# Two f16 parts for the long heads' probabilities and values: three f16 products in place of one f32 product

## The chip, the cores and the metric

The kernel runs on all 8 cores of one Trainium2 chip, one batch entry on each, with no exchange between them. The metric is the device time of the slowest core in microseconds (us), from the first to the last instruction and the little that lies around them. In this kernel TensorE multiplies tiles of the on-chip memory SBUF into the accumulator memory PSUM, VectorE and ScalarE work on tiles in both, GpSimd on tiles in SBUF, and SyncE starts most transfers. Each engine works through its own list of instructions in order; they meet at semaphores.

## The reference

A block of four layers on x (8 x 256 x 256) with a context (8 x 1601 x 256). The change touches the first layer alone, an attention with 8 groups of keys and values and 2 query heads for each group, once over the 256 own tokens and once over the 1601 context tokens:

```python
ln_out = _ln(hidden_states, ln_w, ln_b)
qx = _fp8_linear_pertensor(ln_out, wqx, wqx_scale, qx_in_scale).reshape(b, s, g, hpg, d)   # g=8, hpg=2, d=128
qx = _ln(qx, qxln_w, qxln_b)
kvx = jnp.einsum('bsi,oi->bso', cond, w_kv_x)
kx, vx = jnp.split(kvx, 2, axis=-1)
kx = _ln(kx.reshape(b, sc, g, d), kxln_w, kxln_b)
vx = vx.reshape(b, sc, g, d)
# _gqa: softmax(q k^T / sqrt(d)) v
xout = _gqa(qx, kx, vx).reshape(b, s, nh * d)
cat = jnp.concatenate([core, xout], axis=-1)     # core: the same over the own tokens
catq = _div_clamp_fp8(cat, proj_smooth)
```

Behind it follow a mixing layer, a linear attention over the context and a layer with the 102 largest of 1024 features kept for each token.

## The kernel before

**Stages.** Some 125 us load the inputs, split the context into two f16 parts and make the linear attention's context sums; the first group's items run inside this stretch (the loop over t, lines 716 and 1049). Then comes the loop over U (lines 740, 1063, 1481 and 518, for ScalarE, TensorE, VectorE and GpSimd): 8 groups of 5 units. It takes the span from about 127 to 516 us. The rest, some 120 us, is the tail of the other layers.

**Units.** Unit r=0 of a group holds the scores of both own-token heads. Units 1 to 4 are the long ones: two heads times two halves of 128 query rows, each against 1601 keys in 13 tiles (the last of 65 rows). A unit's way: TensorE makes the scores in PSUM (`scores`), VectorE takes the row maximum and scales it (`maxima`, lines 1275 and 1277), ScalarE takes the exp into `xp` with the row sum (`exps`, line 634), TensorE turns `xp` tile by tile into the two PSUM banks `pT` (`turn`), the turned tiles are copied to `pT_cross` in SBUF (`take_turned`), and TensorE multiplies values by `pT_cross` into `pO` (`outputs`, lines 944 to 946; the product itself is line 820). There is one set of score banks, so the next unit's scores wait for the exp (`s_free`).

**Chunks.** The 13 tiles of a unit are turned in four chunks of 4, 4, 4 and 1 tiles, in the banks 0, 1, 0, 1. Chunks 0 and 1 are turned in one call, 2 and 3 in a later one (`which` is 0 or 1), both within the following unit U+1. In a call VectorE copies chunk 1, ScalarE chunks 0, 2 and 3. A bank is free (`t_free`) when its chunk has been copied.

**Items.** While a group runs, TensorE also makes the next group's operands, 17 small items placed by hand in four slots per unit (`ITEMS`, line 68). Items 3 to 9 are the context keys and values, two tiles each (item 9 one): ScalarE evicts the keys to `kn` with a scale and the values to `v32` in f32 (lines 591 and 592). Items 10 to 16 turn normalised queries and keys, which ScalarE splits into f16 with a rest on GpSimd (`low_part`, line 442). An item in slot 2 of units 1 to 4 uses a score bank and waits for the unit's exp.

**Order of one unit U in each list.** TensorE: scores of U, slot 0, outputs, turn chunks 0 and 1 of U-1, slot 1, outputs, slot 2, turn chunks 2 and 3 of U-1, slot 3. ScalarE: slot 0, outputs, chunk copies 0/1 of U-1, exp of U (units 0 and 2: behind slot 1), slot 1, outputs, slot 2, chunk copies 2/3, slot 3, a part of the weights' squares. VectorE: maximum of U, `take_turned(U - 1, 0)`, quantised outputs, in unit 0 the weight scales and a third of the weight split, `probabilities` (waits for the exp; reciprocal and a diagonal), `take_turned(U - 1, 1)`, a third of the weight split in units 1 and 2, `statistics` of queries or keys, quantised outputs, in unit 4 the accumulation of a projection. GpSimd: rounded outputs, `normalise`, `low_part`.

Of the kernel before, what the change touches and what calls it, by code (L numbers as in the profile page):

```python
# [20 lines left out]
F16 = mybir.dt.float16  # L21
U16 = mybir.dt.uint16
U32 = mybir.dt.uint32
ALU = mybir.AluOpType
# [20 lines left out]
VALUES = 3  # L45
TINY = 1e-30
HALF_BIAS = 127 << 22
LH, LD, LF = 16, 16, 64
# [57 lines left out]
def build(nc, x, ctx_t, mask, wg, wp, cols, rows, ident_in, gamma, beta, factors, w_small, wf, wsyn, wout, bv_rows, out):  # L106
    es = ExitStack()
    with es:
# [81 lines left out]
        xp = sb("xp", [P, 2, TP])  # L190
        pT_cross = sb("pT_cross", [P, 2, TT, S])
        pT_self = sb("pT_self", [P, HPG, ST, S])
        mx, nmx = sb("mx", [P, 2, 4]), sb("nmx", [P, 2, 4])
# [83 lines left out]
        nat_in, var_ready, norm_ready = sem("nat_in"), sem("var_ready"), sem("norm_ready")  # L277
        staged, lo_made = sem("staged"), sem("lo_made")

        max_ready, exp_done, p_ready = sem("max_ready"), sem("exp_done"), sem("p_ready")  # L280
# [22 lines left out]
        def turned(u, c):  # L303

            if u == 0:
                return pT[c % 2][:], flat(pT_self[:, c])
            lo, hi = chunks(u)[c]
            m, s = tile_rows(hi - 1), (u - 1) % 2
            return (pT[c % 2][0:m, 0:(hi - lo) * P].rearrange("p (t s) -> p t s", s=P),
                    pT_cross[0:m, (u - 1) // 2, lo:hi, s * P:s * P + P])  # L310

# [62 lines left out]
        def _(sp_):  # L374
# [29 lines left out]

            sp_.wait_ge(lo_made, 7 * NG)
            sp_.dma_start(facs, factors.rearrange("p (r n) -> p r n", r=8)).then_inc(fac_in, 16)
            for n, s in enumerate((1, 0)):
# [5 lines left out]
        def _(pool):  # L413
# [23 lines left out]
            def low_part(j, n):  # L437

                pool.wait_ge(staged, seen.next(staged))
                k = seen.n[id(staged)] - 1  # L440
                o, w = operand(j, n)
                pool.tensor_tensor(o[1], stage[:, k % 2, 0:w], o[0], ALU.subtract).then_inc(lo_made, 1)  # L442

            def round_outputs():
# [65 lines left out]
            pool.tensor_tensor(lroot[:], ltop[:], root_col[:], ALU.pow).then_inc(lroot_ready, 1)  # L510
            normalise(0)
            low_part(0, 10)
            low_part(0, 12)
            normalise(1)
            low_part(0, 11)
            normalise(2)
            low_part(0, 13)
            for U in range(STEPS + 2):
# [3 lines left out]
                if r != 4:  # L522
                    for _ in outputs_done:
                        round_outputs()
                if r == 1 and more:
                    normalise(0)
                for slot in range(4):
                    for n, g in items_at(U, slot):
                        if n >= 10:
                            low_part(g % 2, n)  # L530
                if r == 4:
                    for _ in outputs_done:
                        round_outputs()
# [34 lines left out]
        def _(act):  # L568
# [5 lines left out]
            def item(n, G, slot=0):  # L574
# [12 lines left out]
                elif n < 10:  # L587
                    t = 2 * (n - 3)
                    m, k = (P, 2) if n < 9 else (TAIL, 1)
                    kv_ = bank.rearrange("p (s c) -> p s c", s=2)[0:m, 0:k]  # L590
                    copy(kn[0:m, t:t + k, :], kv_[:, :, 0:D], gsp[0:m, j, 3:4])
                    copy(v32[0:m, G % VALUES, t:t + k, :], kv_[:, :, D:2 * D]).then_inc(free, 1)
                else:

                    c = {10: 0, 11: 1, 12: 2}.get(n, 3)
                    w = operand(j, n)[1]
                    k = seen.next(staged) - 1
                    if k >= 2:
                        act.wait_ge(lo_made, k - 1)
                    act.activation(stage[:, k % 2, 0:w], bank[:, 0:w], ACT.Identity, bias=ln16[:, 4 + c:5 + c],  # L600
                                   scale=ln16[:, c:c + 1]).then_inc(free, 1)
                    act.drain()
                    copy(operand(j, n)[0][0], stage[:, k % 2, 0:w])
                    act.drain().then_inc(staged, 1)  # L604
# [34 lines left out]
            def take_turned(U, which):  # L639
                u = U % UNITS  # L640
                for c in range(len(chunks(u))):
                    if c // 2 == which:
                        full = seen.next(t_full[c % 2])
                        if not turned_by_vector(c):
                            src, dst = turned(u, c)
# [162 lines left out]
        def _(pe):  # L808
# [118 lines left out]
            def outputs(U, late):  # L927
                for g, h, part, after in outputs_at(U):
# [13 lines left out]
                    else:  # L942
                        tiles = {HALF[0]: range(0, TT // 2), HALF[1]: range(TT // 2, TT)}.get(part, range(TT))
                        i = product(pO[:, s0 * P:s1 * P], [(v32[0:tile_rows(t), g % VALUES, t, :],
                                                            pT_cross[0:tile_rows(t), h - 2, t, s0 * P:s1 * P])
                                                           for t in tiles], first=part != HALF[1], last=part != HALF[0])
                        if part not in (HALF[0], TILE[0]):
# [220 lines left out]
        def _(dve):  # L1168
# [47 lines left out]
            def package_scales(p):  # L1216
# [8 lines left out]
                if p < NG:  # L1225
# [3 lines left out]
                    ts(gv[:, 0:1], col["s_v"], winv[:, 0:1], ALU.mult)  # L1229
                    ts(gv[:, 1:2], cinv[:, 0:1], winv[:, 1:2], ALU.mult)  # L1230
                    dve.drain()
# [65 lines left out]
            def take_turned(U, which):  # L1297
                u = U % UNITS
                for c in range(len(chunks(u))):
                    if c // 2 == which:  # L1300
                        full = seen.next(t_full[c % 2])
                        if turned_by_vector(c):
                            src, dst = turned(u, c)
# [380 lines left out]
```

## Time and profile before

| | before |
|---|---|
| time, median of 3 runs (range) | 639.46 us (639.0 to 640.06) |
| profiled execution: time / span of the slowest core | 640.24 us / 638.4 us |
| spans of the 8 cores | 627.4 to 638.4 us |
| ScalarE busy in the span | 377.7 us (59%) |
| GpSimd busy in the span | 297.2 us (47%) |

Busy times are sums of one engine's instructions on the slowest core. The clock TensorE was granted is given as a share of 2.4 GHz. An engine's idle time is written behind the instruction that ended it, with the engine and line that released it.

### The profile page before, as it was taken

The numbers are of one execution on the slowest core, as the hardware profiler recorded it, in microseconds if no ns is written. First come the engines' busy times: TensorE is split into PE (matmuls) and PEld (weight loads), VectorE is DVE, ScalarE is ACT, GpSimd is POOL, SyncE is SP. The second block draws the span as 40 slices with busy tenths as digits, with TensorE's granted clock in tenths as the row PEclk, the third lists the DMA queues.
The fourth block names the chain that finished last, engine by engine and source line by source line (L and its number), as shares of the span: only waits on it lengthen the run. The fifth ranks groups of instructions, "written<-read, shape, count | busy, mean of one in ns | idle before, by whom it ended". The sixth has DMA issues, their size and how long they took to land.

```text
span 638.4 us, 10980 instructions; the slowest of 8 cores (627.4 to 638.4 us)
## 1 busy us (share of the span) xinstructions
PE 536.9 (84%) x3564; PEld 403.2 (63%) x3564; DVE 437.2 (68%) x1211; ACT 377.7 (59%) x714; POOL 297.2 (47%) x526
## 2 busy tenths in 40 slices
PE   0797989988899899989989989989989788867445
PEld 0366878567776777777868868778757666422132
DVE  1847553775878778688688688685676635589466
ACT  1382555568667757857856856865857355255510
POOL 2000145338547547627718727745753516334450
PEclk9996999799999999999999999999989898899958
DMA  8202020002002002002001001000630000000000
GB/s 199 104 2 100 2 100 2 2 15 86 2 0 101 1 2 101 1 1 99 2 2 34 2 2 34 2 1 2 240 131 2 1 2 0 0 2 1 1 0 16
DMA packets 5752, 22.16 MB, mean 35 GB/s; under 512 B 1216, under 2 KB 2368, under 8 KB 4288
## 3 DMA queue, kind: packets, MB, share of 16 engines
q1 hardware_dynamic: 5168, 20.88, 9.4%
q10 hardware_dynamic: 528, 0.59, 0.7%
q8 instruction: 28, 0.46, 0.3%
q14 instruction: 28, 0.23, 0.1%
HBM read 21.21 MB, written 0.26 MB: 34 GB/s over the span
## 4 chain that ended last, share of the span: by engine, by line
PE 32%; issue 27%; DVE 10%; POOLq 10%; ACT 8%; POOL 5%; DVEq 3%; ACTq 2%; DMA 1%; SPq 0%
PE pS L820 10%; PE pM L820 8%; PE pO L820 6%; PE pT L923 3%; ACT xp L634 3%; DVEq L1276 2%; ACTq L637 2%; DMA ident<-ident_in 1%; ACT stage L600 1%; POOLq L450 1%; POOLq L452 1%; POOLq L544 1%; POOLq L484 1%; PE pT L1044 1%; POOL kx L442 1%
## 5 line engine op out<-in xcount | busy, mean ns | idle before, releaser
L820 PE MATMUL pO<-pT_cross,v 128*128 128x256 f32 (+3 forms) x442 | 95.4, 368 | 0.0
L434 POOL TENSOR_SCALAR nat<-nat,minus_n,rstd_n 128x128 f32<-128x128 f32 x184 | 86.5, 485 | 4.1 <-issue 4.1
L820 PEld LDWEIGHTS pO<-pT_cross,v 128*128 128x128 f32 (+1 forms) x442 | 78.0, 191 | 8.6
L820 PE MATMUL pS<-kx,qk 128*128 128x512 f16 (+1 forms) x384 | 72.1, 338 | 6.1 <-POOL kx L442 5.0
L923 PE MATMUL pT<-ident,xp 128*128 128x128 f32 (+1 forms) x480 | 66.4, 278 | 12.9 <-DVE xp L1173 7.5
L572 ACT ACTIVATE nat<-pM,gsp 128x256 f32<-128x256 f32 x82 | 36.2, 463 | 68.4 <-PE pM L820 66.5
L634 ACT ACTIVATE xp<-pS,nmx,expscale 128x1601 f32<-128x1601 f32 x32 | 54.0, 1688 | 23.2 <-DVE nmx L1173 23.2
L923 PEld LDWEIGHTS pT<-ident,xp 128*128 128x128 f32 (+1 forms) x480 | 55.2, 143 | 16.9 <-DVE xp L1173 8.9
L1275 DVE TENSOR_REDUCE mx<-pS 128x1 f32<-128x1601 f32 x32 | 58.1, 1816 | 8.1 <-PE pS L820 7.8
L820 PEld LDWEIGHTS pS<-kx,qk 128*128 128x128 f16 x384 | 35.1, 99 | 44.8 <-POOL kx L442 6.9
L428 POOL TENSOR_TENSOR vare_n<-mv_q,eps_col 128x10 f32<-128x10 f32 x8 | 1.7, 208 | 123.6 <-DVE mv_q L1265 123.6
L820 PE MATMUL pM<-w16m,ctx_space 128*128 128x256 f16 (+1 forms) x456 | 56.7, 273 | 1.5 <-ACT stage L600 1.2
L973 PE MATMUL pS<-bd_sb,ident 128*128 128x512 f32 x88 | 46.0, 650 | 13.6 <-DVEq L1599 11.3
L449 POOL TENSOR_TENSOR xT_space<-fbf,fm 128x256 f32<-128x256 bf16 x32 | 21.3, 666 | 60.0 <-DVE fm L1174 58.7
L572 ACT ACTIVATE pT_cross<-pT 128x512 f32<-128x512 f32 (+1 forms) x96 | 43.3, 486 | 9.3 <-PE pT L923 3.6
L820 PEld LDWEIGHTS pM<-w16m,ctx_space 128*128 128x128 f16 (+1 forms) x456 | 43.2, 99 | 7.4 <-ACT v L572 1.6
L798 ACT ACTIVATE pT_cross<-xp,bound 128x1024 bf16<-128x1024 f32 x23 | 26.4, 1149 | 26.1 <-POOLq L484 19.7
L973 PEld LDWEIGHTS pS<-bd_sb,ident 128*128 128x128 f32 x88 | 16.3, 202 | 39.5 <-DVEq L1599 22.1
L430 POOL TENSOR_TENSOR rstd_n<-vare_n,half_col 128x10 f32<-128x10 f32 (+2 forms) x24 | 38.7, 1611 | 3.4
L442 POOL TENSOR_TENSOR kx<-stage,kx 128x512 f16<-128x512 f32 (+1 forms) x32 | 32.7, 1033 | 15.1 <-ACTq L604 14.0
L442 POOL TENSOR_TENSOR qk<-stage,qk 128x512 f16<-128x512 f32 (+1 forms) x24 | 23.8, 993 | 28.0 <-ACTq L604 28.0
L1284 DVE RECIPROCAL rinv<-rsum 128x1 f32<-128x1 f32 (+1 forms) x40 | 6.6, 164 | 36.8 <-ACTq L637 36.8
(275 smaller groups left out, 1164.4 us busy)
## 6 DMA issues: line engine op xcount, KB each, us to landing
wraw<-wg SPq DMA_DIRECT2D x8, 1024.0 KB, 5.1
wraw<-wp SPq DMA_DIRECT2D x8, 512.0 KB, 5.8
nat<-factors SPq DMA_DIRECT2D x1, 2048.0 KB, 9.6
nat<-ctx_t SPq DMA_DIRECT2D x2, 800.5 KB, 12.9
w16m<-wsyn SPq DMA_DIRECT2D x1, 1024.0 KB, 6.0
w16m<-wout SPq DMA_DIRECT2D x1, 1024.0 KB, 9.3
stage<-w_small ACTq DMA_DIRECT2D x1, 512.0 KB, 8.0
wraw<-w_small SPq DMA_DIRECT2D x2, 256.0 KB, 8.7
```

Source lines behind the costliest of these rows:

```text
L430: pool.tensor_tensor(rstd_n[:, 0:n], vare_n[:, 0:n], half_col[:, 0:n], ALU.pow)
L434: i = pool.tensor_scalar(rows_[:, r, :], rows_[:, r, :], minus_n[:, r:r + 1], rstd_n[:, r:r + 1], ALU.add, ALU.mult)
L442: pool.tensor_tensor(o[1], stage[:, k % 2, 0:w], o[0], ALU.subtract).then_inc(lo_made, 1)
L449: pool.tensor_tensor(fsum, fbf[:, k % 2, :], fm[:, k % 2, :], ALU.add)
L572: return act.activation(o, i, ACT.Copy, scale=scale)
L634: i = act.activation(xp[:, b, 0:T], pS_all[:, 0:T], ACT.Exp, bias=nmx[:, b, 0:1], scale=expscale[:, 1:2], accum_out=rsum[:, b, 0:1])
L637: act.drain().then_inc(exp_done, 1)
L798: act.activation(compared[0], zw[:, 0, :], ACT.Sign, bias=bound[:], scale=-1.0, accum_out=count[:, 0:1])
L820: i = pe.matmul(o, a, b, start=first and n == 0, stop=last and n == len(pairs) - 1, skip_group_check=lax)
L923: i = pe.transpose(pT[c % 2][0:m, (t - lo) * P:(t - lo) * P + P], xp[:, b, at:at + m], ident[:])
L973: pe.matmul(pS[:, 3, :] if bank is None else bank, ident[:], bd_sb[:, 1, :], start=True, stop=True)
L1275: dve.tensor_reduce(mx[:, b, 0:1], pS_all[:, 0:T], AX.X, ALU.max)
```

## The change

The probabilities of the long heads and the values are each kept as two f16 parts (a high part and the rest), and the product over the 13 tiles becomes three f16 products (high times high, rest times high, high times rest) in place of one f32 product. The two f16 parts lie in the memory of the f32 tiles (`pT16` over `pT_cross`, `v16` over `v32`). Both are scaled by powers of two; the inverse goes into the value scale (`gv`).

- Values, items 3 to 9: ScalarE evicts the high half and, once more from the same bank, an f32 copy into one of four staging buffers (`vstage`, in the unused end of `nat`), then drains; GpSimd subtracts (`value_low`). ScalarE waits for a free buffer (`v_split`).
- Probabilities: ScalarE copies all four chunks of a long unit (the high half) and signals `hi_turned`; VectorE makes the rest from the same bank, for all four chunks, and frees the bank. Unit 0 is as before.
- TensorE waits for the group's value parts ahead of the first long product.

The diff, cut to its core:

```diff
+        pT16 = pT_cross[:].rearrange("p h t s -> p (h t s)").bitcast(F16).rearrange("p (h a t s) -> p h a t s", h=2, a=2, t=TT)
+        v16 = [v32[:, j, 0:TT, :].rearrange("p t d -> p (t d)").bitcast(F16).rearrange("p (a t d) -> p a t d", a=2, t=TT) for j in range(VALUES)]
+        vstage = nat[:, V_AT:V_AT + VBUFS * 2 * D].rearrange("p (b k d) -> p b k d", b=VBUFS, k=2)
@@ turned(u, c)
-                    pT_cross[0:m, (u - 1) // 2, lo:hi, s * P:s * P + P])
+                    [pT16[0:m, (u - 1) // 2, a, lo:hi, s * P:s * P + P] for a in range(2)])
@@ SyncE, ahead of the factors' load
             sp_.wait_ge(lo_made, 7 * NG)
+            sp_.wait_ge(v_split, 7 * NG)
@@ GpSimd
+            def value_low(j, n):
+                pool.wait_ge(v_staged, seen.next(v_staged))
+                b = (seen.n[id(v_staged)] - 1) % VBUFS
+                t = 2 * (n - 3)
+                m, k = (P, 2) if n < 9 else (TAIL, 1)
+                pool.tensor_tensor(v16[j][0:m, 1, t:t + k, :], vstage[0:m, b, 0:k, :], v16[j][0:m, 0, t:t + k, :], ALU.subtract).then_inc(v_split, 1)
...
             normalise(0)
+            for n in (3, 4, 5):
+                value_low(0, n)
             low_part(0, 10)
+            value_low(0, 6)
             low_part(0, 12)
+            value_low(0, 7)
             normalise(1)
+            value_low(0, 8)
+            value_low(0, 9)
...
                 if r == 1 and more:
+                    value_low((G + 1) % VALUES, 3)
                     normalise(0)
...
                         if n >= 10:
                             low_part(g % 2, n)
+                        elif n > 3:
+                            value_low(g % VALUES, n)
@@ ScalarE, item
-                    copy(v32[0:m, G % VALUES, t:t + k, :], kv_[:, :, D:2 * D]).then_inc(free, 1)
+                    e = seen.next(v_staged) - 1
+                    if e >= VBUFS:
+                        act.wait_ge(v_split, e - VBUFS + 1)
+                    copy(v16[G % VALUES][0:m, 0, t:t + k, :], kv_[:, :, D:2 * D], V_SCALE)
+                    copy(vstage[0:m, e % VBUFS, 0:k, :], kv_[:, :, D:2 * D], V_SCALE).then_inc(free, 1)
+                    act.drain().then_inc(v_staged, 1)
@@ ScalarE, take_turned
-                        if not turned_by_vector(c):
+                        if u > 0:
+                            src, dst = turned(u, c)
+                            act.wait_ge(t_full[c % 2], full)
+                            copy(dst[0], src, P_SCALE).then_inc(hi_turned[c % 2], 1)
+                        elif not turned_by_vector(c):
@@ TensorE, outputs
-                        i = product(pO[:, s0 * P:s1 * P], [(v32[0:tile_rows(t), g % VALUES, t, :],
-                                                            pT_cross[0:tile_rows(t), h - 2, t, s0 * P:s1 * P])
-                                                           for t in tiles], first=part != HALF[1], last=part != HALF[0])
+                        if h == 2 and part != HALF[1]:
+                            pe.wait_ge(v_split, 7 * (g + 1))
+                        i = product(pO[:, s0 * P:s1 * P], [ab for t in tiles for ab in three(
+                            [v16[g % VALUES][0:tile_rows(t), a, t, :] for a in range(2)],
+                            [pT16[0:tile_rows(t), h - 2, a, t, s0 * P:s1 * P] for a in range(2)])],
+                                    first=part != HALF[1], last=part != HALF[0])
@@ VectorE, package_scales
-                    ts(gv[:, 1:2], cinv[:, 0:1], winv[:, 1:2], ALU.mult)
+                    ts(gv[:, 1:2], cinv[:, 0:1], winv[:, 1:2], ALU.mult, 1.0 / (P_SCALE * V_SCALE), ALU.mult)
@@ VectorE, take_turned
-                        if turned_by_vector(c):
+                        if u > 0:
+                            src, dst = turned(u, c)
+                            dve.wait_ge(t_full[c % 2], full)
+                            dve.wait_ge(hi_turned[c % 2], seen.next(hi_turned[c % 2]))
+                            dve.scalar_tensor_tensor(out=dst[1], in0=src, scalar=P_SCALE, in1=dst[0], op0=ALU.mult,
+                                                     op1=ALU.subtract).then_inc(t_free[c % 2], 1)
+                        elif turned_by_vector(c):
```

## Rows read from the trace of the kernel before

**Rows 1.** The page, part 1: busy us, share of the span, instructions.

```profile
PE   536.9 (84%) x3564; PEld 403.2 (63%) x3564; DVE 437.2 (68%) x1211; ACT 377.7 (59%) x714; POOL 297.2 (47%) x526
```

**Rows 2.** Stretches: length, busy us of PE, PEld, DVE, ACT, POOL, granted clock, DMA.

```profile
228.50:278.90 50.40, 47.19 (x340) 37.89 (x341) 39.30 (x124) 35.98 (x73) 29.23 (x47) 1.00 0.09 33
...
471.00:474.80 3.80, 3.72 (x12) 1.41 (x13) 1.71 (x7) 0.00 (x0) 1.36 (x3) 0.55 0.76 233
```

**Rows 3.** Timeline of TensorE, a middle group and 471: start, length, what, idle before.

```profile
235.53 3.19 PE L820 MATMUL pO<-pT_cross,v 128*128 128x256 f32 x14
238.55 0.61 PE L951 MATMUL pO<-diag,ones 128*128 128x128 f32 x4
239.00 1.47 PE L820 MATMUL pS<-w16m,ctx_space 128*128 128x256 f16 x12
...
240.85 1.47 PE L820 MATMUL pM<-w16m,ctx_space 128*128 128x256 f16 x12
242.16 2.20 PE L820 MATMUL pS<-kx,qk 128*128 128x512 f16 x12
...
471.08 3.90 PE L820 MATMUL pS<-kx,qk 128*128 128x512 f16 x12 [2.43 <-POOL kx L442]
```

**Rows 4.** Timeline of ScalarE, the same group.

```profile
237.93 0.21 ACT L634 ACTIVATION_READ_ACCUMULATOR xp<-pS,nmx,expscale 128x1 f32 x1
...
241.37 0.76 ACT L572 ACTIVATE pT_cross<-pT 128x512 f32<-128x512 f32 x2
...
247.65 1.68 ACT L634 ACTIVATE xp<-pS,nmx,expscale 128x1601 f32<-128x1601 f32 x1
249.22 0.20 ACT L634 ACTIVATION_READ_ACCUMULATOR xp<-pS,nmx,expscale 128x1 f32 x1
...
252.47 0.76 ACT L572 ACTIVATE pT_cross<-pT 128x512 f32<-128x512 f32 x2
...
255.77 1.69 ACT L634 ACTIVATE xp<-pS,nmx,expscale 128x1601 f32<-128x1601 f32 x1 [0.89 <-DVE nmx L1173]
...
260.96 0.76 ACT L572 ACTIVATE pT_cross<-pT 128x512 f32<-128x512 f32 x2
...
277.03 1.69 ACT L634 ACTIVATE xp<-pS,nmx,expscale 128x1601 f32<-128x1601 f32 x1 [1.98 <-DVE nmx L1173]
```

**Rows 5.** Timeline of VectorE, the same group.

```profile
238.71 0.66 DVE L1173 TENSOR_SCALAR w16m<-wraw,comb 128x128 f16<-128x128 f32 x2
...
246.92 0.21 DVE L1173 TENSOR_SCALAR nmx<-mx,expscale 128x1 f32<-128x1 f32 x1
...
250.51 1.06 DVE L1262 BATCH_NORM_STATS2 bnst_k<-nat 128x6 f32<-128x128 f32 x5
...
252.58 1.13 DVE L1174 TENSOR_SCALAR fm<-fm 128x256 bf16<-128x256 bf16 x1
...
260.61 0.88 DVE L1331 SCALAR_TENSOR_TENSOR xres<-pM,proj_scale,xres 128x256 f32<-128x256 f32 x2 [2.42 <-PE pM L820]
262.35 1.22 DVE L1273 TENSOR_REDUCE mx<-pS 128x4 f32<-128x1024 f32 x1 [0.87 <-PE pS L820]
...
265.33 0.69 DVE L1305 COPY pT_cross<-pT 128x512 f32<-128x512 f32 x1
```

**Rows 6.** Groups of instructions, forms apart: busy us and mean ns of one.

```profile
L572 ACT ACTIVATE pT_cross<-pT 128x512 f32<-128x512 f32 x64 | 38.2, 597 | 9.3 <-PE pT L923 3.6 <-issue 0.4
...
L572 ACT ACTIVATE v<-pM 128x256 f32<-128x256 f32 x42 | 15.8, 376 | 0.0
...
L1251 DVE SCALAR_TENSOR_TENSOR w16m<-wraw,rec,w16m 128x512 f16<-128x512 f32 x8 | 6.0, 745 | 0.0
...
L442 POOL TENSOR_TENSOR qk<-stage,qk 128x256 f16<-128x256 f32 x8 | 5.4, 671 | 10.1 <-ACTq L604 10.1
```

**Rows 7.** Timeline of GpSimd, the same group.

```profile
252.47 1.16 POOL L442 TENSOR_TENSOR qk<-stage,qk 128x512 f16<-128x512 f32 x1 [1.16 <-ACTq L604]
```

## What I predict, and how the numbers come out

> **What bounds the kernel now.** I read the page's busy shares first: TensorE is busy 84% of the span and VectorE 68% [rows 1]. That is a mean, so I then cut the span into the eight head groups. A group in the middle takes 50.4 us, with TensorE busy for 47.19 of them and VectorE for 39.30 [rows 2]. So TensorE fills a group almost wholly, and less TensorE work could pay. But each engine runs its list strictly in order, and the chain that closes a unit goes scores (TensorE), maximum (VectorE), exp (ScalarE), next scores. I therefore read the three engines' timelines over one group and marked by E0 to E4 where the exp of each of the five units ends. E2 is 237.93+0.21 = 238.14 and E3 249.22+0.20 = 249.42, 1.77 behind the start of its exp; by the same 1.77, E4 is 255.77+1.77 = 257.54 [rows 4]. Between them stands what ends last:
> - From E2 to E3 VectorE works without a gap from 238.71 on (weight halves, statistics, one quantised output, maximum), and the scaled maximum is ready at 246.92+0.21 = 247.13; the exp starts at 247.65 [rows 4, 5]. So VectorE has 0.5 us to spare there.
> - From E3 to E4 the exp waits for VectorE by name, 0.89 us [rows 4]. Nothing to spare.
> - From E4 on, VectorE waits 2.42 us for the projection and 0.87 for scores, then from 262.35 works without a gap until unit 1's maximum; that exp too waits for VectorE, 1.98 us [rows 4, 5].
>
> So VectorE already closes three of the five stretches, although it is not the busiest engine.
>
> **What goes: TensorE.** Fourteen records of the f32 product take 238.55-235.53 = 3.02 us, 0.216 each; a 256-column f32 product is two records, 0.432. Twelve f16 products of 256 columns take 242.16-240.85 = 1.31, 0.109 each [rows 3]. Three of them are 0.327, so a tile of keys saves 0.105 us, a head of 13 tiles 1.36, a group of two long heads 2.7, the kernel some 22. Taken alone that would be a gain.
>
> **What comes: ScalarE.** Each of the seven value items of a group gets one more eviction of 128x256, 0.376 us [rows 6], with a drain behind it that I put at 0.09, so 0.47 an item and 3.3 a group. Each of the four long units gets one more copy of 128x512 out of PSUM, 0.597 [rows 6], because ScalarE now makes the high half of every chunk: 2.4 a group.
>
> **What comes: VectorE.** Before, it copied one chunk of four per unit, 0.69 [rows 5]. Now it makes the low half of all four: three of 128x512 and one of 65x128, with one PSUM input. The same operation of that width on SBUF takes 0.745 [rows 6]. The trace has none of that width from PSUM: the PSUM copy at 0.69 is the lower bound, and the accumulation's pair of 256 columns from PSUM, 0.88 [rows 5], the upper. I take 0.745, the same operation and width. The small chunk I put at 0.30; a quarter of 0.745 is 0.19. So a unit has 2.53 in place of 0.69, and a group 7.4 more, against 50.4-39.3 = 11.1 us in which VectorE is not busy [rows 2].
>
> **What comes: GpSimd.** Seven subtractions of 128x256 at 0.671 [rows 6], 4.7 a group. They stand ahead of the second normalisation and of the last query and key parts; by the timeline below all of these wait for later statistics, so I cost them at nothing on the path, and at up to 0.67 each if that cover goes. The extra factor on the value scale rides in an existing instruction and costs nothing; TensorE's wait for the value parts is met a group earlier; the factor load's added wait is met before the wait on the last key part that stands ahead of it.
>
> **Where VectorE now waits.** The important part is not the work but the place. In VectorE's list the call for chunks 2 and 3 of the previous unit stands right behind the probabilities and ahead of the weight halves, the statistics, the late quantisation and so of the next maximum. Before, it was empty for VectorE. Now it waits until TensorE has turned the chunks, which it does only after an item that itself waits for the exp, and until ScalarE has evicted that item and copied the chunk. I go through the stretches.
>
> E1 to E2. No chunk of VectorE is late. ScalarE carries two value items and one more copy ahead of the exp; the copy falls in its waiting, the items give 2 x 0.47. **+0.9**, between 0 and 0.9.
>
> E2 to E3. ScalarE copies chunk 2 at 241.37, that is 2.37 behind the start of the item at 239.00 [rows 3, 4]. That item may now start right at the exp's end, since the product before it is 0.75 shorter; with 0.1 for the start and 0.47 for the value part, chunk 2 starts at E2+2.94. Its copy ends at 3.54, the low half at 4.29, that of chunk 3 at 4.6. Then begins what began at 238.71, E2+0.57. Delay 4.0, less the 0.5 to spare: **+3.5**.
>
> E3 to E4. Copies at 252.47, E3+3.05 [rows 4]; the small value item ahead of them adds 0.35. Chunk 2 ends at 4.0, its low half at 4.75, chunk 3's at 5.05. Then begin the statistics that began at 250.51, E3+1.09 [rows 5]. Delay 4.0. Against it, the operation of 128x256 at 252.58 took 1.13 and ended with a GpSimd subtraction that ran from 252.47 for 1.16 [rows 5, 7]; most of that, which I put at 0.9, may fall away. **+3.6**, between 3.1 and 4.0.
>
> E4 to unit 0's maximum. Copies at 260.96, E4+3.42; low halves end at 5.05; the accumulation's 0.88 follows, then the maximum at 6.0 in place of 262.35, E4+4.8 [rows 4, 5]. **+1.2**.
>
> From there to E1. VectorE has no gap. Two low halves (1.49) stand in place of the copy at 265.33 (0.69) [rows 5]: +0.80. Ahead of the late quantised output now stand chunks 2 and 3, whose copies are long done: +1.05. **+1.9**.
>
> Sum 11.1 a group. TensorE's 2.7 do not come off it, as TensorE then waits for VectorE in every stretch but the first. Six groups have all of this: 66.6. The seventh has no weight pieces in units 1 and 2, so that half of the delay falls in waits it has anyway: 5.5. The last has no items, and its chunks come early: the low halves themselves on VectorE, less a shorter last product: 3. Before the loop, seven value items on ScalarE are 3.3, and it waits for TensorE ahead of several: 1.5, between 0 and 3.3. Total 76.6. The profiled execution took 640.24 us, 0.78 over the median of 639.46; on the median this gives **716 us**. With the bounds (low half 0.69 to 0.88 at six places of a group, 3.1 to 4.0, 0 to 0.9, start) the forecast's own range is 700 to 732.
>
> **A rule on the shared port.** What a row shows first: that operation of VectorE ended only when GpSimd's subtraction did, 1.13 long [rows 5, 7]. The Trainium skill, page "SBUF — State Buffer", section "Who interferes with whom", says that a VectorE instruction in a two-port mode and a GpSimd one exclude each other for the whole instruction, whichever comes second waiting. It speaks against the seven added subtractions; the fourth rival has it as a mechanism of this kernel.
>
> **The rivals.**
> 1. VectorE does not stand still for chunks 2 and 3, because TensorE and ScalarE reach them before it does; only unit 0's stretch, which has no gap, grows by 3.1, and 0.9 on ScalarE. Six groups at 4.0 and 5 for the rest: 669. For it: 11.1 us of waits a group. Against it: the item behind the exp stands ahead of the turn on TensorE, and those waits lie elsewhere. 12%.
> 2. TensorE keeps the pace and all added work fits in waits: 22 less, **617**. It decides if VectorE has the low halves of chunks 2 and 3 done before the point at which it now begins its next work (0.57 and 1.09 behind the exp). Against it: chunk 2 is not turned by then. 6%.
> 3. TensorE's clock. After a wait of 2.43 us twelve score products took 3.90, which took 2.20 where TensorE had not waited [rows 3]; the granted clock of those 3.8 us was 0.55, near its lower level of 1.2 GHz, where a middle group has 1.00, the level of 2.4 [rows 2]. By my sum TensorE would wait some 3 to 5 us three times a group. If these 1.70 us all fell on the path, 18 waits would add 31: 747. Against it: right behind these waits VectorE waits for ScalarE, not for TensorE. 10%.
> 4. GpSimd's subtractions hold VectorE: 7 x 0.67 over some 6.5 groups, 31: 747 at the most. Against it: two or three fall where VectorE waits anyway. 8%.
>
> That three f16 products are not shorter than one f32 would change nothing in the forecast, since TensorE is then off the path.
>
> **How the numbers follow.** The forecast has 64%. The range takes in its own bounds and rivals 3 and 4: 682 to 747; rivals 1 and 2, 18%, stay out. A measurement of this kernel tells about 0.2% from no change. Faster is rival 2 and a little: 0.06; the same 0.02; slower 0.92.
>
> **What would show it.** Right: a middle group of about 61 us; VectorE idle some 3 us behind each diagonal in units 2, 3 and 4, released by ScalarE's copy; the exp of each unit waiting for VectorE's maximum; three f16 products a tile at 0.109 with TensorE's busy time down by about 20. Wrong: the late chunks' low halves starting at once behind the probabilities (rival 1), TensorE still without waits (rival 2), score products at half rate on the chain (rival 3), two-port operations of VectorE at over 0.6 us beside the value subtractions (rival 4). The step I trust least is the size of the two waits in units 2 and 3, which make 7 of the 11 us.

## The result and the profile after

| | before | after |
|---|---|---|
| time, median (range), same chip | 639.76 us (639.0 to 643.49) | 709.19 us (708.15 to 714.38) |
| ratio | | 1.1116, 95% interval 1.1073 to 1.1159 |
| profiled execution: span of the slowest core | 638.4 us | 706.5 us |

The forecast was 716 us, slower. In some executions the cores of one die are at a lower granted clock and take longer; the ratios, and the time of late_moved, leave these out. The page, part 1, as [rows 1]:

```profile
PE 541.9 (77%) x3785; PEld 403.8 (57%) x3785; DVE 478.2 (68%) x1307; ACT 411.4 (58%) x802; POOL 328.5 (46%) x582
```

VectorE has 41 us more work, TensorE not less. A middle group, and a short stretch of it that matters below (length, busy us of the five engines, granted clock, DMA, as [rows 2]):

```profile
186.26:246.47 60.21, 46.79 (x355) 37.05 (x353) 43.89 (x136) 40.19 (x85) 32.94 (x54) 0.95 0.08 27
...
209.61:211.53 1.92, 1.92 (x11) 1.86 (x10) 1.77 (x3) 1.07 (x2) 1.75 (x5) 0.50 0.67 271
```

60.2 us where 50.4 stood: all engines have work for less than 47 of them. What it waits for is in VectorE's timeline of this group:

```profile
198.78 0.46 DVE L1212 TENSOR_SCALAR diag<-ident,rinv 128x128 f32<-128x128 f32 x1
201.96 0.88 DVE L1346 SCALAR_TENSOR_TENSOR pT_cross<-pT,pT_cross 128x512 f16<-128x512 f32 x2 [2.72 <-ACT pT_cross L598]
202.76 0.54 DVE L1212 TENSOR_SCALAR w16m<-wraw,comb 128x128 f16<-128x128 f32 x2
...
207.99 0.39 DVE L1365 TENSOR_TENSOR fq<-pO,xn 128x256 bf16<-128x256 f32 x1
...
211.12 0.21 DVE L1212 TENSOR_SCALAR nmx<-mx,expscale 128x1 f32<-128x1 f32 x1
...
217.81 0.89 DVE L1346 SCALAR_TENSOR_TENSOR pT_cross<-pT,pT_cross 128x512 f16<-128x512 f32 x2 [3.06 <-ACT pT_cross L598]
218.61 1.05 DVE L1301 BATCH_NORM_STATS2 bnst_k<-nat 128x6 f32<-128x128 f32 x5
...
220.68 0.23 DVE L1213 TENSOR_SCALAR fm<-fm 128x256 bf16<-128x256 bf16 x1
...
228.85 0.88 DVE L1346 SCALAR_TENSOR_TENSOR pT_cross<-pT,pT_cross 128x512 f16<-128x512 f32 x2 [3.52 <-ACT pT_cross L598]
```

Behind the diagonal of units 2, 3 and 4 VectorE stands still for some 3 us, released by ScalarE's copy, with the weights, the statistics and the next maximum behind it. That was forecast. TensorE's and ScalarE's timelines of the same time show what was not:

```profile
195.35 2.46 PE L856 MATMUL pO<-pT_cross,v 128*128 128x256 f16 x21
197.65 0.61 PE L990 MATMUL pO<-diag,ones 128*128 128x128 f32 x4
...
208.53 1.28 PE L856 MATMUL pO<-pT_self,v 128*128 128x256 f32 x4 [3.32 <-DVE fq L1365]
209.61 1.92 PE L959 MATMUL pT<-ident,xp 128*128 128x128 f32 x8
```

```profile
211.56 0.60 ACT L598 ACTIVATE pT_cross<-pT 128x512 f16<-128x512 f32 x1 [0.26 <-PE pT L959]
212.05 1.68 ACT L665 ACTIVATE xp<-pS,nmx,expscale 128x1601 f32<-128x1601 f32 x1
```

The f16 product has its forecast price, (197.65-195.35)/21 = 0.110 us for 0.109. But at 208.53 TensorE has waited 3.32 us for `pO`, which VectorE's late quantisation (207.99) has to read first, and the turn behind it takes 1.92 us at a granted clock of 0.50, the lower level of 1.2 GHz; the same eight transposes take 1.04 elsewhere. So ScalarE's copies come late, and the exp of unit 3 starts behind them at 212.05, although its maximum was ready at 211.33. The wait for `pO` alone does not do that. In the second group of core 0 TensorE waited as long, the turn ran at 1.04 us, and the exp began 0.04 behind the maximum (206.69+0.21):

```profile
204.10 1.10 PE L856 MATMUL pO<-pT_self,v 128*128 128x256 f32 x4 [3.32 <-DVE fq L1365]
...
205.04 1.04 PE L959 MATMUL pT<-ident,xp 128*128 128x128 f32 x8
...
206.69 0.21 DVE L1212 TENSOR_SCALAR nmx<-mx,expscale 128x1 f32<-128x1 f32 x1
...
206.94 1.69 ACT L665 ACTIVATE xp<-pS,nmx,expscale 128x1601 f32<-128x1601 f32 x1
```

Groups 2 to 6 of the eight cores make 40 such places. In four the turn takes 1.04 and E2 to E3 is 14.5 to 14.7 us; in the other 36 it takes 1.5 to 1.9 and E2 to E3 is 15.4 to 16.1, on the mean 1.2 longer. The list of waits (us in all, times, longest) has the loop of three engines in it:

```profile
DVE pT_cross L1346 <- ACT pT_cross L598: 72.6, 39, 3.5
...
ACT xp L665 <- DVE nmx L1212: 37.0, 16, 4.5
PE pT L959 <- DVE pT_cross L1346: 28.5, 16, 3.5
...
PE pO L856 <- DVE fq L1365: 17.6, 7, 3.3
```

And the groups by form (count, busy, mean ns, idle before) have the two added operations, VectorE's low half and GpSimd's value part:

```profile
L1346 DVE SCALAR_TENSOR_TENSOR pT_cross<-pT,pT_cross 128x512 f16<-128x512 f32 x96 | 63.5, 686 | 73.3 <-ACT pT_cross L598 72.6 <-issue 0.3
...
L459 POOL TENSOR_TENSOR v<-nat,v 128x256 f16<-128x256 f32 x48 | 34.4, 730 | 53.6 <-ACTq L623 52.6 <-issue 1.0
```

### The profile page after: what moved, and what is told of

Same layout as the page of the kernel before. It is cut to its first block, busy times and chain, and to the rows that moved or that the text cites. A ratio compares the mean times of both kernels' runs of the same rounds, so it can differ in the third digit from the quotient of the medians.

```text
span 706.5 us, 11855 instructions; the slowest of 8 cores (701.1 to 706.5 us)
## 1 busy us (share of the span) xinstructions
PE 541.9 (77%) x3785; PEld 403.8 (57%) x3785; DVE 478.2 (68%) x1307; ACT 411.4 (58%) x802; POOL 328.5 (46%) x582
## 4 chain that ended last, share of the span: by engine, by line
issue 28%; PE 18%; DVE 15%; ACT 14%; POOLq 9%; POOL 7%; DVEq 6%; ACTq 2%; DMA 1%; SPq 0%
PE pS L856 6%; PE pM L856 5%; ACT xp L665 4%; PE pO L856 3%; ACT nat L598 3%; POOL nat L443 2%; ACT stage L631 2%; DVEq L1315 2%; PE pT L959 2%; ACT pT_cross L598 2%; DVE bnst_k L1301 2%; DVE w16m L1290 2%; DMA ident<-ident_in 1%; DVE w16p L1290 1%; ACT qk L598 1%
## 5 line engine op out<-in xcount | busy, mean ns | idle before, releaser
L1346 DVE SCALAR_TENSOR_TENSOR pT_cross<-pT,pT_cross 128x512 f16<-128x512 f32 (+1 forms) x128 | 69.7, 584 | 73.3 <-ACT pT_cross L598 72.6
L959 PE MATMUL pT<-ident,xp 128*128 128x128 f32 (+1 forms) x480 | 74.6, 299 | 29.8 <-DVE pT_cross L1346 28.5
L443 POOL TENSOR_SCALAR nat<-nat,minus_n,rstd_n 128x128 f32<-128x128 f32 x184 | 82.1, 464 | 4.1 <-issue 4.1
L959 PEld LDWEIGHTS pT<-ident,xp 128*128 128x128 f32 (+1 forms) x480 | 61.4, 155 | 36.4 <-DVE xp L1212 17.8
L856 PE MATMUL pO<-pT_cross,v 128*128 128x256 f16 (+3 forms) x663 | 79.1, 280 | 0.0
L856 PEld LDWEIGHTS pO<-pT_cross,v 128*128 128x128 f16 (+1 forms) x663 | 65.5, 104 | 8.6
L598 ACT ACTIVATE pT_cross<-pT 128x512 f16<-128x512 f32 (+1 forms) x128 | 59.5, 513 | 18.5 <-PE pT L959 12.8
L856 PE MATMUL pM<-w16m,ctx_space 128*128 128x256 f16 (+1 forms) x456 | 58.8, 279 | 6.0 <-ACT nat L598 4.2
L459 POOL TENSOR_TENSOR v<-nat,v 128x256 f16<-128x256 f32 (+1 forms) x56 | 37.4, 686 | 53.6 <-ACTq L623 52.6
L1012 PE MATMUL pS<-bd_sb,ident 128*128 128x512 f32 x88 | 47.1, 666 | 13.7 <-DVEq L1645 10.2
```

The source lines that it names most:

```text
L443: i = pool.tensor_scalar(rows_[:, r, :], rows_[:, r, :], minus_n[:, r:r + 1], rstd_n[:, r:r + 1], ALU.add, ALU.mult)
L459: pool.tensor_tensor(v16[j][0:m, 1, t:t + k, :], vstage[0:m, b, 0:k, :], v16[j][0:m, 0, t:t + k, :], ALU.subtract).then_inc(v_split, 1)
L598: return act.activation(o, i, ACT.Copy, scale=scale)
L856: i = pe.matmul(o, a, b, start=first and n == 0, stop=last and n == len(pairs) - 1, skip_group_check=lax)
L959: i = pe.transpose(pT[c % 2][0:m, (t - lo) * P:(t - lo) * P + P], xp[:, b, at:at + m], ident[:])
L1012: pe.matmul(pS[:, 3, :] if bank is None else bank, ident[:], bd_sb[:, 1, :], start=True, stop=True)
```

## The experiments

The diffs are cut to their core. All kernels are read in the same way: on ScalarE's timeline of core 2, the time from the start of one unit's exp to the next, as a mean over the first six groups. E1-E2 runs from unit 1's exp to unit 2's, and so on; E4-U0 ends at unit 0's first exp. Times are medians (late_moved: the mean of two executions), ratios are to before in the same series (before had 638.9 to 642.05 us there).

| kernel | E1-E2 | E2-E3 | E3-E4 | E4-U0 | U0-E1 | group | time | ratio (95%) |
|---|---|---|---|---|---|---|---|---|
| before | 9.66 | 11.16 | 7.95 | 10.55 | 10.46 | 49.8 | | 1 |
| after | 10.56 | 15.18 | 10.90 | 12.03 | 11.68 | 60.4 | 709.19 | 1.1116 (1.1073 to 1.1159) |
| wait_alone | 9.66 | 13.97 | 10.10 | 11.13 | 10.34 | 55.2 | 680.27 | 1.0600 (1.0522 to 1.0679) |
| no_low | 10.44 | 11.79 | 8.50 | 11.00 | 9.99 | 51.7 | 653.33 | 1.0198 (1.0143 to 1.0253) |
| values_only | 10.44 | 11.66 | 8.58 | 10.63 | 10.39 | 51.7 | 655.51 | 1.0225 (1.0156 to 1.0294) |
| evict_only | 10.40 | 11.06 | 7.77 | 10.55 | 10.43 | 50.2 | 646.0 | 1.0072 (1.0042 to 1.0101) |
| subtract_only | 9.94 | 10.96 | 8.64 | 10.76 | 10.39 | 50.7 | 645.97 | 1.0062 (1.0031 to 1.0094) |
| four_products | 11.18 | 15.71 | 10.91 | 12.01 | 11.41 | 61.2 | 717.92 | 1.1199 (1.1145 to 1.1253) |
| late_moved | 12.51 | 12.34 | 9.25 | 11.10 | 11.79 | 57.0 | 693.8 | 1.082, no interval |
| late_but_first | 10.54 | 12.54 | 9.41 | 11.19 | 11.75 | 55.4 | 692.02 | 1.0799 (1.0712 to 1.0885) |
| before_shift | 10.74 | 11.16 | 7.49 | 10.75 | 7.33 | 47.5 | 621.57 | 0.9718 (0.9670 to 0.9766) |
| late_shift | 11.12 | 11.64 | 9.12 | 10.99 | 8.73 | 51.6 | 656.57 | 1.0279 (1.0219 to 1.0340) |
| after_shift | 10.95 | 15.26 | 10.90 | 13.05 | 9.65 | 59.8 | 709.61 | 1.1040 (1.0939 to 1.1142) |
| no_low_shift | 10.89 | 11.29 | 8.48 | 11.12 | 7.09 | 48.9 | 631.47 | 0.9832 (0.9781 to 0.9884) |

**The wait without the work (wait_alone).**

```diff
@@ ScalarE, take_turned
-                            copy(dst, src).then_inc(t_free[c % 2], 1)
+                            copy(dst, src).then_inc(hi_turned[c % 2] if u > 0 and c >= 2 else t_free[c % 2], 1)
@@ VectorE, take_turned
+                        elif u > 0 and c >= 2:
+                            dve.wait_ge(t_full[c % 2], full)
+                            dve.wait_ge(hi_turned[c % 2], seen.next(hi_turned[c % 2]))
+                            dve.tensor_copy(probe[0:64, c % 2:c % 2 + 1], pT[c % 2][0:64, 0:1]).then_inc(t_free[c % 2], 1)
```

> The kernel before, with f32 product and all copies as they were, plus only the wait: at the late call VectorE waits for ScalarE's copies of chunks 2 and 3 and then copies one column of 64 rows into a spare tile (not used) before the bank is freed. Theory: 3.2 us more in E2 to E3, 2.9 in E3 to E4, 0.4 behind E4, 6.5 us in each of six groups and 2 in the seventh: about 681 (665 to 690). Rival 'added work': two tiny copies cost little, 641 to 646. Rival 'clock': between.

680.27 us, as expected of the forecast's theory. Its list of waits:

```profile
DVE probe L1311 <- ACT pT_cross L574: 72.0, 24, 3.8
```

72.0 us of waiting, where after has 72.6, with no low half made: the place of the call alone costs 0.060 x 640 = 38 us, over half of the loss. TensorE's clock is no rival here in E2 to E3: in 27 of the 40 places the turn of unit 3 takes 1.04 us, and E2 to E3 is 14.2 there for 14.3 in the others, both on the mean.

**The change without VectorE's low halves (no_low), and the values part alone (values_only).** The first leaves the low half of the probabilities out (the high one is used twice), and ScalarE frees the bank; the second is before with the second eviction, the drain and GpSimd's subtraction, in f32 in the staging buffer.

```diff
-                            copy(dst[0], src, P_SCALE).then_inc(hi_turned[c % 2], 1)
+                            copy(dst[0], src, P_SCALE).then_inc(t_free[c % 2], 1)
@@ VectorE, take_turned
-                            dve.wait_ge(t_full[c % 2], full)
-                            dve.wait_ge(hi_turned[c % 2], seen.next(hi_turned[c % 2]))
-                            dve.scalar_tensor_tensor(out=dst[1], in0=src, scalar=P_SCALE, in1=dst[0], op0=ALU.mult,
-                                                     op1=ALU.subtract).then_inc(t_free[c % 2], 1)
```

> The changed kernel without VectorE's part for the long units: no low half of the probabilities is made, ScalarE's copy frees the bank, and the three products use the high half where the low one stood, so the result leaves the low half out. ScalarE's and GpSimd's added work and TensorE's f16 products stay. Theory: with VectorE free of the late chunks the rest is cheap, and TensorE's 2.7 us a group show in part: about 625 (612 to 642). Rival 'added work on ScalarE and GpSimd': 660 to 700.

> The kernel before plus the values' part alone: the second eviction into the staging buffer, its drain, and GpSimd's subtraction (in place, its result not used), with the f32 product. Theory: 0.8 us a group from ScalarE ahead of unit 2's exp and 0.5 at the start: about 645 (640 to 649). Rival 'GpSimd's subtractions hold VectorE': up to 7 x 0.67 in 6.5 groups, 31, so 655 to 670.

Both missed: 653.33 for 625, 655.51 for 645. TensorE's saving is real in the first; its page:

```profile
PE 520.3 (80%) x3785; PEld 388.3 (60%) x3785; DVE 432.4 (66%) x1179; ACT 410.4 (63%) x802; POOL 331.0 (51%) x582
```

That is 16.6 us of TensorE less than before, and the kernel is as slow as the one without that saving. So the saving seems to buy nothing in this order of work; the two kernels differ in ScalarE's and VectorE's chunk copies as well, so the pair alone does not show it (four_products below does). And the values part costs 14 us (10 to 19 by its interval), not 7. The next two runs take it apart.

**The values part in two (evict_only, subtract_only).** Both on before; subtract_only has ScalarE's drain, but no second copy; a drain of GpSimd stands ahead of every fourth subtraction.

```diff
@@ evict_only, ScalarE, item
+                    copy(vstage[0:m, (n - 3) % VBUFS, 0:k, :], kv_[:, :, D:2 * D]).then_inc(free, 1)
+                    act.drain()
@@ subtract_only, GpSimd, value_low
+                if b == 0:
+                    pool.drain()
+                pool.tensor_tensor(vstage[0:m, b, 0:k, :], v32[0:m, j, t:t + k, :], v32[0:m, j, t:t + k, :], ALU.subtract).then_inc(v_split, 1)
```

> The kernel before, plus ScalarE's second eviction of each value item into a spare place and the drain behind it; GpSimd subtracts nothing. The values part with the subtraction had taken +14 us, and its groups were longer by 0.78 us from E1 to E2, 0.49 from E2 to E3 and 0.63 from E3 to E4. Theory that GpSimd's subtractions hold VectorE: only the 0.78 remains, six groups of it and up to 1.5 at the start, 645 us (643 to 648). Theory that ScalarE's items themselves come too late in units 2 and 3: all three remain, 653 to 656.

> The kernel before, plus GpSimd's seven subtractions of a group (the value parts from themselves, into a spare place, behind the same drain of ScalarE); no second eviction. Theory that the subtractions hold VectorE's weight and quantisation work: 0.5 to 0.65 us in each of the stretches E2 to E3 and E3 to E4, with 0.09 for the drain some 1.2 a group, 647 us (644 to 650), and VectorE's low halves of the weights in unit 2 at over 1 us each. Theory that they are hidden: 640, at most 642.

The eviction lengthens E1-E2 by 0.74 and nothing else. The subtraction lengthens E3-E4 by 0.69, E1-E2 by 0.28 and E4-U0 by 0.21; E2-E3 is 0.2 shorter, against the expectation. There VectorE (first two rows) and GpSimd of subtract_only meet as follows; further down, in E3-E4, the other way round:

```profile
243.38 0.78 DVE L1275 SCALAR_TENSOR_TENSOR w16m<-wraw,comb,w16m 128x128 f16<-128x128 f32 x2
244.08 0.77 DVE L1275 SCALAR_TENSOR_TENSOR w16m<-wraw,rec,w16m 128x512 f16<-128x512 f32 x1
...
255.76 1.40 DVE L1198 TENSOR_SCALAR fm<-fm 128x256 bf16<-128x256 bf16 x1
```

```profile
244.28 1.61 POOL L456 TENSOR_TENSOR nat<-v 128x256 f32<-128x256 f32 x2
246.05 1.18 POOL L456 TENSOR_TENSOR nat<-v 128x256 f32<-128x256 f32 x2 [0.16 <-issue]
...
254.96 1.00 POOL L456 TENSOR_TENSOR nat<-v 128x256 f32<-128x256 f32 x2 [0.16 <-issue]
255.92 1.15 POOL L446 TENSOR_TENSOR qk<-stage,qk 128x512 f16<-128x512 f32 x1
```

At 244 VectorE is first, keeps its 0.77, and GpSimd's pair takes 1.61, the next one 1.18. At 255.76 VectorE's mask comes while two subtractions run (254.96 to 255.96), GpSimd's query part follows at once, and the mask ends only with that: 1.40. This meeting is not new. In before the mask meets the query part alone in three of the first six groups of core 2 and takes 0.86 to 1.13, in the other three 0.23; with the subtractions it is five of six, at 1.25 to 2.03. In values_only the eviction shifts both lists, and E2-E3 is hit as well (VectorE, then GpSimd):

```profile
240.84 1.25 DVE L1277 SCALAR_TENSOR_TENSOR w16m<-wraw,comb,w16m 128x128 f16<-128x128 f32 x2
242.01 1.21 DVE L1277 SCALAR_TENSOR_TENSOR w16m<-wraw,rec,w16m 128x512 f16<-128x512 f32 x1
```

```profile
241.05 3.44 POOL L454 TENSOR_TENSOR nat<-nat,v 128x256 f32<-128x256 f32 x4
```

1.25+1.21 in place of 0.78+0.77 is 0.9 us on a stretch that VectorE closes. It happens in four of the first six groups of core 2, where E2-E3 is 11.94; the fifth, without it, has 11.11. So the mean E2-E3 is 0.6 to 0.7 longer than with either part alone, some 4 us in six groups: most of what 14.4 is above the parts, 4.6 and 4.0 us by their ratios. The Trainium skill, page "SBUF — State Buffer", section "Who interferes with whom", says that a VectorE instruction with two SBUF inputs contends with a GpSimd one that reads SBUF, and that whoever comes first keeps the shared ports. The weight halves, with their two inputs, agree: VectorE keeps 0.77 where it was first, and takes 1.21 where GpSimd's row of subtractions ran already. The mask has one input; the rule that fits it is the one on two-port modes that the prediction draws on, and there too GpSimd was first.

**A fourth product (four_products).** After, with `(a[1], b[1])` added to each tile's three products.

> The kernel after, with the product of the two low halves as a fourth f16 product of each tile: thirteen more of 0.109 us a head, 2.8 us a group, 22.7 in all on TensorE. Theory that TensorE is off the path, so that neither its saving nor its loss counts: 709 us (707 to 713). Theory that TensorE's time still counts in full: 732.

1.1199 against 1.1116: 5 us of the 22.7 at most, as the two intervals overlap. The table's row is from a core with a lower granted clock than most: cores 2 and 3 were granted 0.895 and 0.891, and their mean group is 61.2 us. The other six, at 0.925 to 0.938, have 60.0 to 60.5, where after has 60.1 to 60.7 on its eight. So TensorE is off the path, as argued.

**The late call moved (late_moved).**

```diff
                 if turns:
-                    take_turned(U - 1, 1)
...
                 quantise(U, 1)
+                if 0 < U < STEPS:
+                    take_turned(U - 1, 1)
```

> The changed kernel with one call moved in VectorE's list: the low halves of chunks 2 and 3 of the previous unit come behind the weight halves, the statistics and the late quantised output instead of ahead of them. All work is the same. Theory (VectorE stands still at the late chunks, and what is queued behind them closes the unit): most of the +4.1 us of E2 to E3 and the +2.8 of E3 to E4 goes, some 6 us in each of six groups, so 709 falls to about 670 (655 to 685). Rival 'the added work costs, wherever it stands': 700 to 710. Rival 'TensorE's clock and its waits': the half-rate stretches would mostly stay, 690 or more.

A miss: 693 and 694 us, in the range of the rival with TensorE's waits and clock. E2-E3 and E3-E4 did come back by 2.8 and 1.7, but E1-E2 grew by 2.0. The cause is in unit 0. There the weight pieces and the probabilities stood ahead of the call already, and TensorE waited 3.24 us for its banks in after; now the quantised output stands ahead of it too (VectorE, then TensorE, core 1):

```profile
230.49 0.42 DVE L1365 TENSOR_TENSOR fq<-pO,xn 128x256 bf16<-128x256 f32 x1
...
231.75 0.88 DVE L1346 SCALAR_TENSOR_TENSOR pT_cross<-pT,pT_cross 128x512 f16<-128x512 f32 x2
```

```profile
232.58 1.94 PE L959 MATMUL pT<-ident,xp 128*128 128x128 f32 x8 [4.46 <-DVE pT_cross L1346]
234.32 1.91 PE L856 MATMUL pM<-w16m,xq 128*128 128x128 f16 x16
...
239.15 1.47 PE L856 MATMUL pS<-w16m,ctx_space 128*128 128x256 f16 x12
```

TensorE waits 4.46, and the turn and the item behind it take 1.94 and 1.91 us at a granted clock of 0.50 (232.58 to 236.20), for 1.06 each in after_shift, where TensorE did not wait there. So unit 1's first item in a score bank starts 4.5 us behind the exp (234.69), in after 2.0 (248.50 behind 246.47). The wait went from VectorE to TensorE, and from there into the items that unit 2's exp waits for.

**Moved in units 2 to 4 only (late_but_first).** As late_moved, but in unit 0 the call stays where it was.

> The kernel after with VectorE's late call moved behind the quantisation in units 2, 3 and 4, but left in its place in unit 0. With the call moved in all four units the mean group had 12.5 us from E1 to E2 (10.6 after), 12.4 from E2 to E3 (15.2), 9.2 (10.9), 11.1 (12.0) and 11.8 (11.7). Theory that in unit 0 the moved call makes TensorE wait for the chunks that come behind the weight pieces (4.5 us, released by VectorE) and so delays unit 2: E1 to E2 comes back to 10.6, six groups are 12 us shorter than with all four moved, 684 us (680 to 690). Theory that E1 to E2 is long for another reason (TensorE at half rate, or unit 4's chunks): 693 to 699.

E1-E2 is back at 10.54, so the place in unit 0 was the cause there (the expectation names the weight pieces; what had come ahead of the call was the quantised output). The time, 692.02, lies between the two theories: its four executions go from 686 to 696, and the mean group is 1.6 shorter than in late_moved, not 2.1.

**The weight pieces moved (before_shift, late_shift, after_shift, no_low_shift).** VectorE's three weight pieces of a group are made in units 1, 2 and 4 in place of 0, 1 and 2; on before, on late_but_first, on after and on no_low.

```diff
-                if r == 0 and G < NG:
-                    split_weights(G + 2, 0)
...
-                if 1 <= r < 3 and G < NG:
-                    split_weights(G + 2, r)
+                if r in (1, 2, 4) and G < NG:
+                    split_weights(G + 2, (1, 2, 4).index(r))
```

> The kernel before, with VectorE's three pieces of the next weight split (unit 0: 267.78 to 272.32, 4.5 us in the profile of before; units 1 and 2) made in units 1, 2 and 4 instead. Theory that VectorE closes the stretch from unit 0's maximum to E1, as the prediction read it: unit 0's interval loses what TensorE waits there for VectorE, 1.4 us, up to 2, in eight groups 10 to 14 us, less 1 or 2 for unit 4, where VectorE waits 2.4 and 0.9 us before: 628 to 632 us. Theory that TensorE or ScalarE takes the bound over at once, or that unit 4 loses as much: 638 to 645.

> The kernel with the late call moved in units 2 to 4 (six groups 332 us in its trace, 690 by its ratio to before), with the weight pieces moved as well. If VectorE closes unit 0's stretch there too, 1.5 to 2.5 us a group less, 674 to 682 us; still slower than before by some 6%, as VectorE's low halves in units 2 and 3 and the values part stay. If not, 688 to 695.

before_shift beats both kernels: 621.57 us, 2.8% under before and more than expected. U0-E1 falls by 3.1, E1-E2 rises by 1.1. At unit 0's probabilities VectorE now waits for the exp, where before it came out of the weight pieces:

```profile
262.45 0.18 DVE L1284 RECIPROCAL rinv<-rsum 128x4 f32<-128x4 f32 x1 [0.93 <-ACTq L637]
```

So the reading of before that VectorE closed this stretch was right. late_shift gains still more, 1.0799 to 1.0279. Against before_shift the changed kernel then costs 1.0279/0.9718 = 1.058, half of its loss, and TensorE's busy time there is 522.2 us, 14.7 under before.

> The kernel after with the weight pieces made in units 1, 2 and 4, the late call left in its old place. With the call moved as well it took 657 us, and with the call moved alone 690, against 709. Theory that the wait in the late call costs what it cost, whatever stands behind it: 657 and some 19 to 30 us more, 676 to 690. Theory that the wait was dear because the weight pieces stood behind it: 660 to 668.

> The kernel after without VectorE's low halves (the high half used twice, so the result lacks the low half), and with the weight pieces made in units 1, 2 and 4. The kernel before with that order took 622 us, the same without low halves in the old order 14 more than before. Theory that the values part on ScalarE and GpSimd costs about 14 in any order and TensorE's saving of 20 us of busy time still counts nothing: 634 to 638. Theory that with VectorE eased TensorE sets the pace and its saving counts: 612 to 622.

after_shift missed both theories: 709.61, nothing gained. U0-E1 falls by 2.0, but the piece moved to unit 4 no longer fills a gap; it stands behind the late call (E4-U0 +1.0), and unit 3's `pO` wait is as long as ever. VectorE, then TensorE, core 1:

```profile
281.11 0.88 DVE L1346 SCALAR_TENSOR_TENSOR pT_cross<-pT,pT_cross 128x512 f16<-128x512 f32 x2 [3.53 <-ACT pT_cross L598]
281.92 0.54 DVE L1212 TENSOR_SCALAR w16m<-wraw,comb 128x128 f16<-128x128 f32 x2
```

```profile
261.44 1.10 PE L856 MATMUL pO<-pT_self,v 128*128 128x256 f32 x4 [3.40 <-DVE fq L1365]
```

no_low_shift (the low half left out, as in no_low) came out between its theories, 0.9832: 7 us over before_shift, where no_low has 13 over before. E1-E2 is only 0.15 longer than in before_shift, not 0.78. Whether TensorE's saving now counts, or another work hides the eviction there, these runs don't separate.

## Why the prediction was right, and where it was not

The direction, the size and the mechanism hold: a middle group of 60.2 us (61 forecast), VectorE standing still behind the diagonals, the wait alone worth 38 us. Rivals 1 and 2 fall with wait_alone and no_low. Term by term, from the profiled groups (186.26 to 246.47 against 226.70 to 277.03):

| step | forecast | measured |
|---|---|---|
| E1 to E2 | +0.9 | +0.78 |
| E2 to E3 | +3.5 | +4.06 |
| E3 to E4 | +3.6 (3.1 to 4.0) | +2.79 |
| E4 to unit 0's maximum and on to E1 | +3.1 | +2.25 |
| six groups | 66.6 | 62.0 (63.5 on the mean of the eight cores) |
| seventh group; last and tail; start | 5.5; 3; 1.5 | 3.5; 2.2; 0.4 |

- **The low half's size.** Taken at 0.745, it measures 0.686, the lower bound; the pair of 512 and the small chunk is 0.88, not 1.05, two of 512 are 1.28. That is most of what made the last row too long, and about a third of it in E3 to E4, where the statistics begin at 218.61, E3+4.8 in place of 5.1. Most of the rest there is the operation of 1.13 that GpSimd held before: it takes 0.23, wholly the 0.9 of which the forecast kept only half.
- **E2 to E3, right in VectorE's part, with TensorE's clock missing.** VectorE's maximum came 3.9 later, for 4.0 forecast. In the four places with a turn of 1.04 us the stretch is 14.6 on the mean, 3.3 above the 11.3 that groups 2 to 6 have in before, close to the 3.5 forecast. In the other 36 the 0.5 to spare did not come off: the exp waits for ScalarE's copies, behind a turn at the lower clock, which follows TensorE's wait for `pO`. The forecast had followed VectorE's delay only to the maximum, not to the bank that the same list frees ahead of it, and its sum had put the clock at nothing.
- **The values part.** "I cost them at nothing on the path" failed for GpSimd's subtractions. The part costs 14 us alone for 7 forecast (0.9 in six groups and 1.5). ScalarE's side was priced rightly: no row of before showed the drain, put at 0.09, and from a value's eviction to ScalarE's next instruction it is now 0.76 us (193.33 to 194.09, core 6) for 0.26 before, 0.50 more where 0.47 was forecast. So rival 4 is a part of the truth: of its 31 us the subtractions cost 4 alone and 10 beside the eviction (14.4-4.6). The low halves' stretches, no_low to after, are 8.6 a group where 10.2 was forecast. The two errors have opposite signs, so that the total is closer than its terms is in part luck.
- **TensorE.** That its saving would not come off the time held (no_low, four_products). That its busy time would fall by 20 did not: 541.9. no_low shows the saving; in after TensorE's waits are mostly followed by work at the lower clock, as in those 36 places. Rival 3, which had 10%, is thus a part of the truth too: 1.2 us in most of the groups in E2 to E3, an estimate of 5 us from these means, not 31. What the clock costs in the other stretches was not taken apart.
- **The range.** The bounds that the forecast names give some 703 to 727, a little less than its 700 to 732, and no sum in it leads to the 682 at the low end of the range stated.

## What to carry to other kernels

An added wait in an in-order list costs what stands behind it, so put the call where the data are ready, and then look who needs its result next: moving it back freed VectorE and stopped TensorE. A wait of TensorE that ends in time by itself can still cost by the lower clock behind it. Before making the engine with the highest busy share faster, move work off the stretch in which another engine has no gap; here that gave 2.8% with no instruction added or left out. Work put on an idle engine is not free when its memory port is another's: price it beside what that one does at that moment.

## What the hardware showed unexpectedly

VectorE's low half from PSUM (0.686 us, 0.64 in a pair) is shorter than the same operation and width on SBUF in the profile before (0.745 [rows 6]); SBUF was the wrong neighbour to take its price from. After a wait of 3.2 to 3.3 us the same turn of TensorE took 1.04 us in four places and up to 1.92 in 36; after 2.0 to 2.3 us, in wait_alone, it took 1.04 in 27 of 40. And one meeting of VectorE and GpSimd has two prices: 0.77 for VectorE where it was first, 1.21 where GpSimd's subtractions stood in a row.
